# Causal attention: the softmax rescale moved from VectorE to GpSimd, and P·V placed ahead of the transposes

**Trace summary.** How to read it: one execution, slowest core, us unless ns; L and a number is a source line. 1 busy time by engine, 2 the same in 40 slices (tenths; PEclk the granted TensorE clock), 3 DMA queues, 4 the chain that set the end, 5 groups by cost and what they waited for, 6 DMA issues and landing times.

```text
span 4990.8 us, 70849 instructions; the slowest of 8 cores (4974.2 to 4990.8 us)
## 1 busy us (share of the span) xinstructions
PE 2970.7 (60%) x15058; PEld 1522.9 (31%) x15058; DVE 2884.5 (58%) x10818; ACT 1897.1 (38%) x5448; POOL 149.6 (3%) x292
## 2 busy tenths in 40 slices
PE   3235634566667777776642564356766777777655
PEld 1012411233333444442211232123333334444322
DVE  4345457777666666663224554777766666666322
ACT  0210024455555555552112001345555555555311
POOL 0000000000000000000000000000000000000000
PEclk9987855555555555557765786555555555555677
DMA  0221110000000000001122111000000000000111
GB/s 2 72 59 34 38 36 3 3 3 3 2 2 2 2 2 2 2 2 47 59 77 75 34 34 48 3 3 3 3 2 2 2 2 2 2 2 2 35 55 47
DMA packets 76974, 101.30 MB, mean 20 GB/s; under 512 B 7780, under 2 KB 61172, under 8 KB 75543
## 3 DMA queue, kind: packets, MB, share of 16 engines
q1 hardware_dynamic: 63768, 75.78, 4.9%
q0 software_dynamic: 12800, 20.99, 1.2%
HBM read 75.77 MB, written 16.78 MB: 19 GB/s over the span
## 4 chain that ended last, share of the span: by engine, by line
DVE 35%; PE 30%; ACT 17%; issue 12%; DMA 4%; DVEq 2%; ACTq 0%; SPq 0%; POOL 0%; POOLq 0%
DVE mxl L664 10%; PE pb L874 8%; PE pb L637 5%; ACT pt L742 4%; PE pb L1061 4%; ACT pt L754 3%; PE pb L840 3%; ACT ptT L852 3%; PE pb L555 3%; ACT pt L726 3%; PE pb L967 2%; DVE pt L811 2%; PE pb L496 2%; DMA wbf<-wqkvT 2%; DVEq L115 2%
## 5 line engine op out<-in xcount | busy, mean ns | idle before, releaser
L840 PE MATMUL pb<-identS,pt 128*128 128x128 bf16 x4352 | 595.9, 303 | 1168.6 <-ACT ptT L852 602.3
L726 ACT ACTIVATE pt<-pb,mxl 128x512 bf16<-128x512 f32 x768 | 529.3, 689 | 1080.3 <-DVE mxl L671 1035.7
L840 PEld LDWEIGHTS pb<-identS,pt 128*128 128x128 bf16 x4352 | 395.3, 131 | 1521.3 <-issue 1501.5
L664 DVE TENSOR_REDUCE mxl<-pb 128x1 f32<-128x512 f32 x768 | 530.2, 690 | 362.1 <-PE pb L637 361.5
L637 PE MATMUL pb<-KO,QO 32*128 32x512 bf16 (+3 forms) x1280 | 708.5, 561 | 0.0
L637 PE MATMUL pb<-KE,QE 32*128 32x512 bf16 (+3 forms) x1280 | 704.8, 551 | 0.0
L852 ACT ACTIVATE ptT<-pb 128x512 bf16<-128x512 bf16 (+3 forms) x1280 | 616.1, 522 | 71.9 <-PE pb L840 65.6
L874 PE MATMUL pb<-ptT,V 128*64 128x128 bf16 x4352 | 564.2, 311 | 0.6
L754 ACT ACTIVATE pt<-scd,mxl 128x128 bf16<-128x128 f32 x512 | 205.0, 400 | 821.6 <-DVE mxl L700 804.3
L874 PEld LDWEIGHTS pb<-ptT,V 128*64 128x64 bf16 x4352 | 446.4, 167 | 94.7 <-issue 84.3
L811 DVE TENSOR_SCALAR pt<-pt,mxl 128x512 bf16<-128x512 bf16 (+3 forms) x1664 | 408.3, 304 | 58.5 <-DVE mxl L794 4.2
(11 more groups left out here) (94 smaller groups left out, 3322.2 us busy)
## 6 DMA issues: line engine op xcount, KB each, us to landing
xtinS<-x SPq DMA_DIRECT2D x64, 512.0 KB, 3.4
wbf<-wqkvT SPq DMA_DIRECT2D x48, 512.0 KB, 3.9
y<-x3b POOLq DMA_DIRECT2D x32, 512.0 KB, 2.9
woF<-woutT SPq DMA_DIRECT2D x8, 1024.0 KB, 5.1
On<-ost POOLq DMA_DIRECT2D x256, 16.0 KB, 1.7
t_th_sin_hi<-th_sin_hi SPq DMA_DIRECT2D x2, 1024.0 KB, 6.2
t_th_sin_lo<-th_sin_lo SPq DMA_DIRECT2D x2, 1024.0 KB, 9.6
t_th_cos_hi<-th_cos_hi SPq DMA_DIRECT2D x2, 1024.0 KB, 11.9
```

The lines of the kernel that those rows point to most:

```text
L664: w_=widths[s_]: e.reduce_max(ml.ap()[:, mi:mi + 1], pb[bk][0:128, 0:w_], AX.X),
L726: par=par, mi=mi: e.activation(out=ptil[par].ap()[:, SPW * s_: SPW * s_ + w_], in_=pb[bk][0:128, 0:w_], func=AF.Exp, scale=0.125, bias=ml. ...
L840: e.transpose(bank[0:128, 128 * j:128 * j + 128], ptil[par].ap()[:, SPW * s_ + 128 * j: SPW * s_ + 128 * j + 128], ident.ap()),
```

**Starting point.**

| what | value |
|---|---|
| time, median of 3 runs | 4991.57 us (4990.32 to 4998.16) |
| the profiled execution: time / span of its slowest core | 4992.33 us / 4990.8 us |
| busy PE / DVE / ACT / POOL | 60% / 58% / 38% / 3% |
| chain that ended last: DVE / PE / ACT / issue | 35% / 30% / 17% / 12% |
| rescale on DVE, L811, 1664 instructions | 408.3 us busy |
| P·V on PE, L874, 4352 matmuls | 564.2 us busy |
| transposes on PE, L840, 4352 | 595.9 us busy, 1168.6 us idle before them, most behind ACT L852 |
| granted TensorE clock, 1000 to 2000 us from the start | 0.50 |

**Task.**

```python
x = x + attn(layernorm(x), w_qkv, b_qkv, w_out, b_out)
x = x + ffn(layernorm(x), G1_R, G2_R, G1_I, G2_I, bias_real, bias_imag)

# attn, per sequence and head
q, k = rope(q, k)
scores = einsum('bhtd,bhsd->bhts', q, k) / sqrt(64)
scores = where(causal, scores, -inf)
probs  = softmax(scores, axis=-1)
out    = einsum('bhts,bhsd->bhtd', probs, v)
# ffn: x_real, x_imag = split(x); out_real = x_real @ Wr.T - x_imag @ Wi.T, out_imag = x_real @ Wi.T + x_imag @ Wr.T
```

**Modification.** The rescale of `ptil` is issued to GpSimd in place of VectorE, with the same operands and semaphores. In the pipeline's step, stage C (P·V of unit g-2) is issued ahead of stage B (the transposes of unit g-1) in place of behind it; VectorE and GpSimd have no instruction in either, and the order on ScalarE stays, since stage C has none there.

```diff
                 for mi, (po, pw) in enumerate(parts):
                     wt = [("s_lrec", rec[i]["lrec"])] if mi == 0 else []
-                    S.add("vector",
+                    S.add("gpsimd",
                           lambda e, ml=ml, mi=mi, po=po, pw=pw, par=par:
                           e.tensor_scalar(
                               ptil[par].ap()[:, po:po + pw],
...
                     stage_b_dve(g - 1)
                 if g < NU:
                     stage_a(g)
+                if 2 <= g < NU + 2:
+                    stage_c(g - 2)
                 if 1 <= g < NU + 1:
                     stage_b(g - 1)
-                if 2 <= g < NU + 2:
-                    stage_c(g - 2)
                 if 3 <= g:
                     stage_d(g - 3)
```

**After the run.** Change in run time: -9.5%.

The changed kernel takes 4519.67 us (median; 4516.02 to 4549.05) against 4994.69 us: ratio 0.9051, 95% interval 0.9029 to 0.9073, or 475 us less. The profiled execution has a span of 4523.6 us.

What follows compares the result with a forecast made beforehand. Attention was taken as bound by a loop through three engines, with P·V in it only by TensorE's order. P·V's 400 us and the rescale's 100 us, less 60 us for new limits, gave 440 us: 4550 us, between 4410 and 4720.

Steps and rivals of the forecast that it cites:

- the 60 for new limits: TensorE busy over nine tenths of a late unit and VectorE's loop in middle units: 60 us taken off the gain.
- a loop through TensorE, VectorE and ScalarE: Attention, late units: transposes, P·V, next scores, maxima, exponentials and evictions, back to transposes; 9.46 us between P·Vs.
- A late unit falls to about 7.7 us: Late units: with P·V ahead of the transposes, running during VectorE's and ScalarE's work, from 9.46 to about 7.7 us.
- About 400 us of P·V could go: Whole span: P·V holds 8% of the chain, about 400 us, all of which could go.
- The rescale's 2% of the chain, about 100 us: Rescale on VectorE: 2% of the chain, about 100 us, supposed in early, short units; costs nothing in late ones.
- the sum of 500 us: P·V's 400 us and the rescale's 100 us of the chain: a gain of 500 us at most.
- GpSimd may be four times slower than VectorE and still be hidden: Rescale in late units: its result is first wanted 5.5 us after it starts, so a slower GpSimd stays hidden.
- A GpSimd rescale of over 2 us for 512 columns: Strongest way to slower: it, or one holding up VectorE's accesses, bounds every unit, near 5200 us; slower 0.06.
- A higher granted clock: TensorE under denser work: a higher clock would give more than the forecast; no size given.

**Why the prediction was right.**

The main cause of the outcome is the order on TensorE. With the order changed alone, and the rescale left on VectorE, the kernel took 4635.43 us, 359 of the 475 us; with the rescale moved alone it took 4957.04 us, 38 us less than before. The other 78 us need both parts: on GpSimd the rescale is so slow that it closes a loop of its own in short units, and P·V stands in that loop too until the order takes it out. (A unit below is one head with one block of 128 queries; tt is the number of the block, 0 to 15, and its keys come in one to four spans of up to 512. Short units are those of tt 0 to 7, long units those of tt 8 to 15. P·V is the product of the probabilities with V.)

That the time came so near the forecast (475 us less, forecast 440) is in part luck. The order gave 359 us where 400 stood in the sum. The move of the rescale, once the order was changed, took off 116 us (4635.43 to 4519.67 us) where 100 less the 60 for new limits stood.

- *Attention is bound by a loop through TensorE, VectorE and ScalarE. P·V stands in it only because TensorE works in order, and leaves it when it is issued ahead of the transposes.* Right in long units. The chain of late units now goes from the last transposes straight to the next scores, and P·V has left the chain's list, where it held 8%.
- *A late unit falls to about 7.7 us.* Right: at tt = 15 from 9.68 to 7.74 us. Nearly all of that is the order's: 7.82 us with the order alone, 9.67 us with the move alone.
- *About 400 us of P·V could go.* Nearly: long units took 2097 us in all before and 1728 us with the order alone, 369 us less. Short units gave nothing with the order alone (1107 and 1105 us), since another loop held them, between VectorE and ScalarE, without an instruction of TensorE.
- *The rescale's 2% of the chain, about 100 us, lies in short units.* The place was right: before, the rescale held 8% to 11% of the chain between 700 and 1150 us, and is not among its larger lines after 1300 us. The term was too small for what leaves with it. With the order changed, short units took 1105 us with the rescale on VectorE, 1002 us with it on GpSimd, and 953 us with the GpSimd rescale cut to 16 columns, 152 us less than the first. So the sum of 500 us was no upper bound either: with the cut rescale the kernel was 538 us faster than before.
- *GpSimd may be four times slower than VectorE and still be hidden, in late units.* Right there: an instruction of 512 columns takes 1558 ns on GpSimd and took 351 ns on VectorE, 4.4 times as long, and long units take 1717 us with it and 1716 us with the one cut to 16 columns. The five rescale instructions of a unit of tt = 14 take 6.12 us of about 7.5 us.
- *About 60 us are given back to new limits, VectorE's loop in middle units and a full TensorE.* The size was about right, by luck, and the cause was not the one named. GpSimd takes it: with the rescale cut to 16 columns the kernel took 4457.14 us, 63 us less than the changed one. In the traces 49 us of this lie in short units and 1 us in long ones; the rest is outside attention, where one traced core had slower projections. In short units the slow rescale stands in a loop over two units: rescale, transposes, scores, exponentials, factors. The rescale alone held 29% of the chain between 1000 and 1150 us.
- *A GpSimd rescale of over 2 us for 512 columns would bind every unit and make the kernel slower.* It takes 1558 ns, and did not come to that. Nor does it hold up VectorE's maxima of the scores: for 512 columns, read from PSUM, these take 692 ns on average, and took 690 ns; for the 128 columns of the masked block, read from SBUF, they take 286 ns, as before. What a rescale of over 2 us would do wasn't tried.
- *A higher granted clock would give more.* Not seen. The clock stayed at 0.50 (1.2 GHz) between 1000 and 1800 us, with TensorE busy for 89% of the last 100 us of this stretch. Between 1950 and 2000 us it was 0.64, in part at 2.4 GHz, with TensorE busy for 85%; units of tt = 15 took about 7.7 us there, as in the 50 us before at a clock of 0.57.

What the rescale costs on either engine goes by its form. On GpSimd after, and then on VectorE before (busy us, mean ns, idle before):

```profile
L811 POOL TENSOR_SCALAR pt<-pt,mxl 128x512 bf16<-128x512 bf16 x768 | 1190.0, 1558 | 367.3 <-DVE mxl L794 366.8
L811 POOL TENSOR_SCALAR pt<-pt,mxl 128x128 bf16<-128x128 bf16 x640 | 379.9, 597 | 1255.6 <-DVE mxl L794 1255.6
L811 POOL TENSOR_SCALAR pt<-pt,mxl 128x384 bf16<-128x384 bf16 x128 | 158.4, 1237 | 35.4 <-DVE mxl L794 35.4
L811 POOL TENSOR_SCALAR pt<-pt,mxl 128x256 bf16<-128x256 bf16 x128 | 117.4, 917 | 35.8 <-DVE mxl L794 35.8
```

```profile
L811 DVE TENSOR_SCALAR pt<-pt,mxl 128x512 bf16<-128x512 bf16 x768 | 236.9, 351 | 43.1 <-DVE mxl L794 2.5
L811 DVE TENSOR_SCALAR pt<-pt,mxl 128x128 bf16<-128x128 bf16 x640 | 148.9, 250 | 7.5 <-DVE mxl L794 0.2
```

On GpSimd that is (1558 - 597) / 384 = 2.50 ns for each further column, on VectorE (351 - 250) / 384 = 0.26 ns. The Trainium skill, "GPSIMD Engine Reference", section "Engine selection", has one-input elementwise work on GpSimd at roughly line rate. The trace does not bear that out for this one, a bf16 multiplication by a factor for each partition.

**What to carry to other kernels.**

Where an engine with in-order issue waits for another in every round, look for work of its own that the wait's chain doesn't need, and issue it into the wait: here the exchange of two stages alone took a long unit from 9.68 to 7.82 us with no instruction less. Read the loop for each size of work by itself: the same kernel was held by a loop with P·V in long units and by one with the rescale in short ones, so the two parts of the change paid in different places; and they gave more together than the sum of both, since the order also took P·V out of the loop that the slow rescale closed. A slow engine off the loop is free only as long as its result is wanted late, and what it costs is found by making it cheap: here GpSimd's share of the chain (6%) was four times what the cut to 16 columns gave back (1.4%), since the next loop took over.

**What the runs showed of the hardware beyond that.**

The traces show no price for GpSimd and VectorE working side by side in the operations that can be compared. Between 1700 and 1800 us the maxima of 512 columns (L664), read from PSUM, took 692 ns beside a GpSimd that was busy for 82% of the time, and 692 ns in the kernel before, where GpSimd had only a few DMA issues. The maxima that read SBUF (L696, 128 columns) took 286 ns on average over the whole span, before and after. The 768 GpSimd rescales of 512 columns took between 1552 and 1571 ns each. No wide VectorE operation from SBUF to SBUF, as the rescale itself was, ran beside GpSimd in these kernels' attention, so nothing is shown for one. A rescale on GpSimd of 16 columns, one thirty-second of the widest, still took 322 ns, a fifth of it.
